# One core: product 0's masks made one a slot, in the slot of their piece, and the reciprocals of a batch ahead of the third weight tile

## The chip, the cores and the metric

The kernel runs on one core of a Trainium2 chip. The metric is device time in microseconds for one execution, the lower the better. Its engines are named here as the profile has them: PE is TensorE (PEld its weight loads), DVE is VectorE, ACT is ScalarE, POOL is GpSimd, and SP is SyncE, which issues DMAs only (SPq in a timeline). Each engine runs its own list of instructions in order, and the lists meet at semaphores.

## The reference

Two graph layers over x of 8 batches, 2048 nodes, 128 features, with one adjacency matrix of 2048 x 2048.

```python
# layer 0: Chebyshev convolution, both hop chains with the same adjacency
h = relu(layernorm(x))
x1 = h @ adj;  x2 = 2 * (x1 @ adj) - h          # einsum over nodes
x = x + relu(concat(h, x1, x2, x1, x2) @ Theta1 + bias)
# layer 1: attention over the nonzeros of adj
h = relu(layernorm(x)) @ w
e = leaky_relu((h @ a_src)[:, :, None] + (h @ a_dst)[:, None, :], 0.2)
x = x + softmax(where(adj > 0, e, -inf)) @ h
```

## The kernel before

**Layer 0** is 14 products (two halves of the batches, seven block products each), and a product is 16 chunks of the adjacency, numbered c = 0 to 223. A chunk is a piece of 128 x 512 values. The program of each engine is written as a loop over slots s: TensorE multiplies chunk s in its slot s, and the other engines do in their slot s what is due then. Slots are places in the five lists, not times: an engine may be in an earlier or later slot than TensorE. During the first 32 slots the 32 jobs of layer 0's input side run too. Job j loads a tile of x (`load_x`), takes statistics and norms on VectorE (`stats_a`, `norms`), normalises on ScalarE (`deviation`, `normalise`), is transposed on TensorE, copied to `ht` on ScalarE (`copy_ht`), rounded to its high part on GpSimd (`high_h`) and subtracted to its low part on VectorE (`low_h`), and is projected by TensorE. The projection's results are taken by ScalarE (`keep_z2`, `stage_z1`) and VectorE (`stage_z0`), and GpSimd stores them (`store_z`).

In slot s stand: on TensorE chunk s, the transposes of job s+3, the projection of job s+2. On ScalarE `copy_ht(s+2)`, then `keep_z2(s+1)`, `stage_z1(s+1)`, the high part of chunk s+3 (`high`), `high_part`, `normalise(s+4)`, `deviation(s+5)`. On VectorE `stage_z0(s+1)`, `norms(s+4)`, `low_h(s+2)`, the low part of chunk s+3, `low_part`, `stats_a(s+6)`. On GpSimd `high_h(s+2)`, `store_z(s)`, then masks. The lists of the statements before slot 1 hold the same for the first jobs. When a product ends, ScalarE copies it out of PSUM (`copy_product`, four in slot 8 and four in slot 16), and `high_part(1, k)` stands at the end of ScalarE's slots 9 to 16.

**The masks** (adjacency > 0, for layer 1) are made on GpSimd from the raw pieces of products 0, 4, 8 and 10. SyncE turns each by a transposing DMA (`turn_mask`, L452) and stores it two steps later (`store_mask`, L460). SyncE's loop runs over c; step c issues in this order:

```python
load_x(j)           # the job with project_slot(j) == c - 1, that is j = c + 1
turn_mask(c - 3)    # waits for mask_ready
store_mask(c - 5)
load_chunk(c)
```

so that behind `turn_mask(s)` come `store_mask(s-2)`, `load_chunk(s+3)` and `load_x(s+5)`. There are four tiles for x and a ring of six for raw chunks.

**Layer 1** takes the 8 batches in turn. VectorE makes 16 weight tiles of 128 x 2048 for a batch (L1106, four buffers), TensorE multiplies each with g in 16 column blocks (L1400) that fill six PSUM banks, three blocks a bank. At the end of a batch (`finish`) VectorE takes the reciprocals of the denominators bank by bank (L1128), ScalarE divides (L908, which frees the bank for the next batch), and VectorE adds the sum to x1 (L1137). Three weight tiles of the next batch stand ahead of `finish` and the fourth behind it.

Of the kernel before, what the change touches and what calls it, by code (L numbers as in the profile page):

```python
# [27 lines left out]
ALU = mybir.AluOpType  # L28
# [5 lines left out]
B, N, D = 8, 2048, 128  # L34
HB = B // 2
W = HB * D
NT = N // P
# [4 lines left out]
NW = 4  # L42
NG = NT // NW
PER = 3
NB = -(-NT // PER)
GC = D + 1
# [4 lines left out]
DMA = 16  # L51
# [15 lines left out]
CHUNKS = 2 * TILES  # L67
MT = 4
PRODUCTS = 14
LAST = PRODUCTS * CHUNKS  # L70
# [5 lines left out]
MASKS = {0: 0, 4: 1, 8: 2, 10: 3}  # L76
# [22 lines left out]
def project_slot(j):  # L99

    return j - 2


def done_slot(n, m):

    return n * CHUNKS + TILES * (m // MT + 1)


def closing_place(i):
# [69 lines left out]
def layers(nc, wide, ident, part_stored, x, adj, theta, bias, gw, a_src, a_dst, z_dram, s_dram, mt_dram, x1_dram, g_dram, ds_dram, pad_dram, out):  # L179

    ctx = ExitStack()
    with ctx:
        def sb(name, shape, dt=F32):
            return ctx.enter_context(nc.sbuf_tensor(name, shape, dt))

        def sem(name):
            return ctx.enter_context(nc.semaphore(name))
# [6 lines left out]
        scaled = sb("scaled", [P, NT, D])  # L194
# [36 lines left out]
        rden = sb("rden", [P, NT])  # L231
        top = sb("top", [2, 1])
        top_diag = sb("top_diag", [2, 2])
        ps = ctx.enter_context(nc.psum_tensor("ps", [P, 8, 512], F32))
# [6 lines left out]
        x1 = [x1_t[:, e] for e in range(2)]  # L241
# [72 lines left out]
        x1_in = [sem(f"x1_in{e}") for e in range(2)]  # L314
# [14 lines left out]
        w_used = sem("w_used")  # L329
        bank_done = sem("bank_done")  # L330
        bank_free = sem("bank_free")
        batch_out = sem("batch_out")
        part_out = sem("part_out")
        inv_done = sem("inv_done")
# [46 lines left out]
        def slot_uses(order, c):  # L381
            return order * (CHUNKS // Q) + c % CHUNKS // Q + 1
# [188 lines left out]
        def _(pool):  # L571
            def make_mask(c):

                n, q = c // CHUNKS, c % Q
                uses = slot_uses(MASKS[n], c)
                if n == APART:
                    pool.wait_ge(second_in[q], slot_uses(len(SUMS), c) * DMA)
                    a = second[:, q, :]
                else:
                    pool.wait_ge(a_in[c % RAW_RING], (c // RAW_RING + 1) * DMA)  # L580
                    a = a_raw[:, c % RAW_RING, :]
                if uses > 1:
                    pool.wait_ge(mask_turned[q], (uses - 1) * DMA)
                nc.gpsimd.tensor_scalar(mask[:, q, :], a, 0.0, None, ALU.is_gt).then_inc(mask_ready, 1)  # L584

            def make_sum(c):

                n, q = c // CHUNKS, c % Q
                pool.wait_ge(a_in[c % RAW_RING], (c // RAW_RING + 1) * DMA)
                pool.wait_ge(second_in[q], slot_uses(SUMS[n], c) * DMA)  # L590
                nc.gpsimd.tensor_tensor(a_raw[:, c % RAW_RING, :], a_raw[:, c % RAW_RING, :], second[:, q, :],  # L591
                                        ALU.add if n == 5 else ALU.subtract).then_inc(sum_ready, 1)
# [10 lines left out]
            def first_high(c):  # L603

                pool.wait_ge(a_in[c % RAW_RING], (c // RAW_RING + 1) * DMA)
                nc.gpsimd.tensor_copy(a_hi[:, c % Q].rearrange("p k c -> p (k c)"),
                                      a_raw[:, c % RAW_RING, :]).then_inc(first_hi, 1)

            def high_h(j):

                pool.wait_ge(ht_ready, j + 1)
                if j >= 2:
                    pool.wait_ge(projected, j - 1)
                nc.gpsimd.tensor_copy(h_hi[:, j % 2, :], ht[:, j % 2, :]).then_inc(ht_hi_ready, 1)

            def store_z(j):

                half, t = job_place(j)
                e = j % 2
                pool.wait_ge(z1_staged, j + 1)  # L620
                pool.dma_start(z_dram[half, 0, t], z_st[:, e, 0, :]).then_inc(z_out[0][e], DMA)
                pool.wait_ge(z0_staged, j + 1)
                pool.dma_start(z_dram[half, 1, t], z_st[:, e, 1, :]).then_inc(z_out[1][e], DMA)
# [39 lines left out]
            first_high(0)  # L663
            first_high(1)
            high_h(1)
            make_mask(0)
            first_high(2)
            make_mask(1)
            make_mask(2)
            high_h(2)  # L670
            store_z(0)
            for c in range(3, 6):
                make_mask(c)
            for s in range(1, LAST + NT):
                for j in range(JOBS):
                    if project_slot(j) == s:
                        high_h(j)
                for j in range(JOBS):
                    if project_slot(j) == s - 2:
                        store_z(j)  # L680
                if 0 <= s + 5 < LAST and (s + 5) // CHUNKS in MASKS:
                    make_mask(s + 5)
                if 0 <= s + 5 < LAST and (s + 5) // CHUNKS in SUMS:
                    make_sum(s + 5)
                for i in range(2 * JOBS):
                    if closing_slot(i) == s:
                        close(i)
                for v in range(JOBS):
                    if c_slot(v) == s - 3:
                        store_x1(v)  # L690
                    if c_slot(v) == s - 8:
                        store_c(v)
                if s == 200:
                    pool.wait_ge(projected, JOBS)
                    nc.gpsimd.memset(pad, 0.0).then_inc(pad_ready, 1)
                    pool.wait_ge(pad_ready, 1)
                    for e in range(2):
                        pool.dma_start(pad_dram[e], pad).then_inc(stored[e], DMA)
                if s == 210:
                    store_ds(0)  # L700
                if s == 228:
                    reduce_max(1, 1)
# [220 lines left out]
        def _(dve):  # L923
# [174 lines left out]
            def weights(i, e, jj, slots):  # L1098

                b = i * 2 + e  # L1100
                dve.wait_ge(t_ready, b + 1)
                dve.wait_ge(mt_in[jj], NW * DMA)
                for u in slots:

                    dve.wait_ge(w_used, b * NT + jj * NW + (u + 1))
                    nc.vector.scalar_tensor_tensor(wt[:, u, :], s_b[e], rq[:, e, 0, bass.ds(jj * NW + u, 1)],  # L1106
                                                   mt[:, jj * NW + u, :], ALU.max, ALU.mult).then_inc(w_ready, 1)

            def finish(i, e, last):


                b = i * 2 + e
                dve.wait_ge(x1_in[e], i * DMA + DMA)

                def add(k):

                    dve.wait_ge(bank_free, b * NB + (NB + k + 2))
                    tiles = slice(k * PER, min(NT, (k + 1) * PER))
                    nc.vector.tensor_tensor(x1[e][:, tiles], scaled[:, tiles, :], x1[e][:, tiles], ALU.add).then_inc(part_out, 1)

                for k in range(NB):
                    first, n = k * PER, min(PER, NT - k * PER)

                    if k < NB - 1:
                        dve.wait_ge(bank_done, b * (NB - 1) + (k + 1))
                    else:
                        dve.wait_ge(w_used, b * NT + (NT + NW))
                    nc.vector.reciprocal(rden[:, first:first + n],  # L1128
                                         ps[:, k, 0:n * GC].rearrange("p (n c) -> p n c", n=n)[:, :, D]).then_inc(inv_done, 1)
                    if last and k >= 1:  # L1130
                        add(k - 1)
                if last:
                    add(NB - 1)
                else:

                    dve.wait_ge(bank_free, b * NB + (2 * NB + 1))
                    nc.vector.tensor_tensor(x1[e], scaled[:, :, :], x1[e], ALU.add).then_inc(batch_out, 1)  # L1137

            def batch(i, e, last=False):

                nxt = (i, 1) if e == 0 else (i + 1, 0)
                weights(i, e, 1, range(NW))
                if not last:
                    own(*nxt)
                weights(i, e, 2, range(NW))
                if not last:
                    clip(*nxt)
                weights(i, e, NG - 1, range(NW))
                if not last:
                    scale(*nxt)  # L1150
                    weights(*nxt, 0, range(NW - 1))
                finish(i, e, last)
                if not last:
                    weights(*nxt, 0, range(NW - 1, NW))

            dve.sem_inc(batch_out, 2)
            nc.vector.memset(span[:, 1:2], 0.0).then_inc(span_done, 1)
# [46 lines left out]
            for s in range(1, LAST + NT):  # L1204
# [59 lines left out]
                for v in range(JOBS):  # L1264
                    if c_slot(v) == s - 2:
                        residual(v)
            weights(0, 1, 0, range(2, NW - 1))
            finish(0, 0, False)
            weights(0, 1, 0, range(NW - 1, NW))

            batch(0, 1)
            with dve.Fori(1, B // 2 - 1) as i:
# [393 lines left out]
```

## Time and profile before

| | |
|---|---|
| time, median of 3 runs | 1229.82 us (1229.69 to 1230.6) |
| the profiled execution's own time | 1228.0 us |
| its span in the trace | 1226.3 us |
| TensorE busy | 1213.8 us, 99% |
| VectorE, ScalarE, GpSimd busy | 936.2, 465.3, 400.6 us |
| mean DMA rate | 183 GB/s |

The span runs from the first to the last recorded instruction. Busy time is the union of an engine's instructions. Times of rows are from the start of the span, in us unless marked ns. What a busy share can't tell is which of the idle or hidden stretches an engine's neighbours depend on; the timelines by engine do.

### The profile page before, as it was taken

To read this page: it belongs to the slowest core of one execution; us is meant where nothing else is said; L and a number is where in the kernel's file an instruction comes from. 1 tells how busy PE (TensorE), PEld (TensorE's weight loads), DVE (VectorE), ACT (ScalarE), POOL (GpSimd) and SP (SyncE) were. 2 spreads that over 40 slices of the span, in tenths; PEclk is the share of its full clock that TensorE was granted. 3 is DMA by queue.
4 is the path that set the end of the run, shared out by engine and by line. 5 is a ranking of instruction groups with operands and counts; after the bars stand their busy time and mean duration, and the time that the engine had idled before them with its cause. 6 is when DMAs were issued, how large, how long until landed. Compare 5 with 4: busy or idle time off the path is not lost.

```text
span 1226.3 us, 21798 instructions
## 1 busy us (share of the span) xinstructions
PE 1213.8 (99%) x7972; PEld 1099.5 (90%) x7972; DVE 936.2 (76%) x1553; ACT 465.3 (38%) x1028; POOL 400.6 (33%) x412
## 2 busy tenths in 40 slices
PE   7999999999999999999999999999999999999998
PEld 7898988888888888888888889999999999999998
DVE  8767689977676667867698979977778777777774
ACT  6788663332332353652356774420101010101101
POOL 6642357565455585335034334110000000000000
PEclk9999999999999999999999999999999999999999
DMA  8986569989997699759668998413213140404011
GB/s 207 260 240 211 196 237 315 316 237 188 305 316 268 221 208 243 250 162 276 180 196 305 312 323 296 129 53 107 78 61 103 34 131 7 137 0 137 1 35 35
DMA packets 216788, 224.26 MB, mean 183 GB/s; under 512 B 79809, under 2 KB 148321, under 8 KB 215681
## 3 DMA queue, kind: packets, MB, share of 16 engines
q1 hardware_dynamic: 204432, 182.04, 51.7%
q0 software_dynamic: 12272, 41.18, 9.0%
q8 instruction: 44, 0.72, 0.2%
q14 instruction: 40, 0.32, 0.1%
HBM read 147.39 MB, written 67.39 MB: 175 GB/s over the span
## 4 chain that ended last, share of the span: by engine, by line
PE 96%; DVE 2%; issue 1%; POOL 1%; ACT 0%; DVEq 0%; POOLq 0%
PE ps L1400 37%; PE ps L1381 16%; PE ps L1383 16%; PE ps L1382 16%; PE ps L1334 2%; PE ps L1295 2%; PE ps L1306 2%; PE ps L1321 1%; PE ps L1322 1%; PE ps L1323 1%; PE ps L1474 1%; DVE h_lo L938 0%; DVE nmr L1031 0%; POOL mask L584 0%; DVE bst L995 0%
## 5 line engine op out<-in xcount | busy, mean ns | idle before, releaser
L1400 PE MATMUL ps<-g,wt 128*128 128x129 f32 (+1 forms) x4032 | 456.8, 276 | 0.0
L1400 PEld LDWEIGHTS ps<-g,wt 128*128 128x128 f32 x4032 | 454.0, 192 | 1.6 <-issue 0.2
L1381 PE MATMUL ps<-parts,a_hi 128*128 128x512 f32 x896 | 354.1, 395 | 0.2 <-DVE blocks L989 0.2
L1383 PE MATMUL ps<-parts,a_lo 128*128 128x512 f32 x896 | 349.1, 390 | 0.0
L1382 PE MATMUL ps<-parts,a_hi 128*128 128x512 f32 x896 | 349.1, 390 | 0.0
L931 DVE TENSOR_TENSOR a_lo<-a_raw,a_hi 128x512 fp32r<-128x512 f32 x224 | 196.0, 877 | 120.9 <-ACT a_hi L724 120.1
L724 ACT ACTIVATE a_hi<-a_raw 128x512 fp32r<-128x512 f32 x221 | 139.5, 631 | 279.1 <-PE ps L1383 272.5
L1383 PEld LDWEIGHTS ps<-parts,a_lo 128*128 128x128 f32 x896 | 168.2, 188 | 35.8
L1381 PEld LDWEIGHTS ps<-parts,a_hi 128*128 128x128 f32 x896 | 168.4, 188 | 33.3 <-DVE blocks L989 0.9
L1382 PEld LDWEIGHTS ps<-parts,a_hi 128*128 128x128 f32 x896 | 168.5, 188 | 32.2
L1106 DVE SCALAR_TENSOR_TENSOR wt<-a_raw,rq,mt 128x2048 f32<-128x2048 f32 x64 | 149.4, 2350 | 44.1 <-PE ps L1400 44.1
L1106 DVE SCALAR_TENSOR_TENSOR wt<-s_b,rq,mt 128x2048 f32<-128x2048 f32 x64 | 149.3, 2346 | 29.8 <-PE ps L1400 29.7
L601 POOL TENSOR_TENSOR blocks<-blocks,zin 128x512 f32<-128x512 f32 x64 | 92.3, 1443 | 79.8 <-DVE blocks L984 34.6
L745 ACT ACTIVATE h<-xt,nmr,rstd 128x128 f32<-128x128 f32 x256 | 105.3, 485 | 21.5 <-DVE nmr L1031 21.2
L944 DVE TENSOR_TENSOR parts<-blocks,parts 128x512 fp32r<-128x512 f32 x112 | 97.9, 874 | 19.7 <-ACT parts L787 19.7
L591 POOL TENSOR_TENSOR a_raw<-a_raw,xt 128x512 f32<-128x512 f32 x64 | 90.7, 1418 | 65.7 <-DMA xt<-sum_scratch 36.9
L908 ACT ACTIVATE scaled<-ps,rden 128x128 f32<-128x128 f32 x128 | 34.4, 410 | 181.8 <-DVE rden L1128 181.8
L655 POOL DMA_DIRECT2D out<-x_t x7 | 8.2, 1178 | 285.6 <-DVE x_t L1137 238.1
L584 POOL TENSOR_SCALAR mask<-a_raw 128x512 bf16<-128x512 f32 x48 | 76.8, 1604 | 28.2 <-DMA a_raw<-in_adj 27.5
L787 ACT ACTIVATE parts<-blocks 128x512 fp32r<-128x512 f32 x112 | 69.4, 620 | 1.3 <-DVE blocks L956 1.3
L814 ACT ACTIVATE rq<-g,dm 128x16 f32<-128x16 f32 x8 | 2.6, 323 | 171.5 <-DVE dm L1083 171.5
L995 DVE BATCH_NORM_STATS2 bst<-xt 128x6 f32<-128x128 f32 x256 | 55.5, 279 | 1.9 <-DMA xt<-in_x 0.7
(112 smaller groups left out, 1042.9 us busy)
## 6 DMA issues: line engine op xcount, KB each, us to landing
a_raw<-in_adj SPq DMA_DIRECT2D x160, 256.0 KB, 4.1
xt<-in_x SPq DMA_DIRECT2D x64, 256.0 KB, 4.1
z_scratch<-z_st POOLq DMA_DIRECT2D x64, 256.0 KB, 3.8
zin<-z_scratch SPq DMA_DIRECT2D x64, 256.0 KB, 4.1
sum_scratch<-a_raw SPq DMA_DIRECT2D x64, 256.0 KB, 4.2
a_raw<-sum_scratch SPq DMA_DIRECT2D x64, 256.0 KB, 4.3
xt<-in_adj SPq DMA_DIRECT2D x48, 256.0 KB, 4.7
g<-g_scratch SPq DMA_DIRECT2D x8, 1040.0 KB, 6.8
```

Source lines behind the costliest of these rows:

```text
L584: nc.gpsimd.tensor_scalar(mask[:, q, :], a, 0.0, None, ALU.is_gt).then_inc(mask_ready, 1)
L591: nc.gpsimd.tensor_tensor(a_raw[:, c % RAW_RING, :], a_raw[:, c % RAW_RING, :], second[:, q, :], ALU.add if n == 5 else ALU.subtract).then ...
L601: nc.gpsimd.tensor_tensor(tile, tile, zin[:, s, :], ALU.add).then_inc(closed, 1)
L724: nc.scalar.activation(a_hi[:, q].rearrange("p k c -> p (k c)"), a_raw[:, c % RAW_RING, :], ACT.Copy).then_inc(hi_ready, 1)
L745: done = nc.scalar.activation(h[:, j % 2, D * b:D * (b + 1)], xt[:, s, b, :], ACT.Relu, bias=nmr[:, s, b:b + 1], scale=rstd[:, s, b:b + 1])
L931: nc.vector.tensor_tensor(a_lo[:, q].rearrange("p k c -> p (k c)"), a_raw[:, c % RAW_RING, :], a_hi[:, q].rearrange("p k c -> p (k c)").bi ...
L944: nc.vector.tensor_tensor(parts[:, k, 1, :], factor_tile(n, k), parts[:, k, 0, :].bitcast(F32), ALU.subtract).then_inc(part_ready, 1)
L1106: nc.vector.scalar_tensor_tensor(wt[:, u, :], s_b[e], rq[:, e, 0, bass.ds(jj * NW + u, 1)], mt[:, jj * NW + u, :], ALU.max, ALU.mult).then ...
L1381: nc.tensor.matmul(acc(n, m), a_hi[:, q, mm, :], hi, start=k == 0, stop=False)
L1382: nc.tensor.matmul(acc(n, m), a_hi[:, q, mm, :], lo, start=False, stop=False)
L1383: last = nc.tensor.matmul(acc(n, m), a_lo[:, q, mm, :], hi, start=False, stop=k == TILES - 1)
L1400: last = nc.tensor.matmul(ps[:, t // PER, col:col + GC], wt[:, u, P * t:P * (t + 1)], g[e][:, jj * NW + u, 0:GC], start=opens, stop=True, ...
```

## The change

The masks of product 0 were made five slots ahead (masks 0 to 5 before slot 1, then mask s+5 in slot s). Now mask 0 stands before slot 1 and mask s in slot s, for s to 15. The masks of the other three products stay five slots ahead. In `finish` the reciprocals of all six banks stand ahead of the third weight tile of the next batch, the sum between the third and the fourth, and the wait for x1 is at the sum and no more at the first reciprocal. The last batch is as it was. SyncE's, ScalarE's and TensorE's lists don't change.

```diff
+def mask_slot(c):
+
+    return c if c < CHUNKS else c - 5
...
             high_h(1)
-            make_mask(0)
             first_high(2)
-            make_mask(1)
-            make_mask(2)
             high_h(2)
             store_z(0)
-            for c in range(3, 6):
-                make_mask(c)
+            make_mask(0)
             for s in range(1, LAST + NT):
...
                     if project_slot(j) == s - 2:
                         store_z(j)
-                if 0 <= s + 5 < LAST and (s + 5) // CHUNKS in MASKS:
-                    make_mask(s + 5)
+                for c in range(1, LAST):
+                    if c // CHUNKS in MASKS and mask_slot(c) == s:
+                        make_mask(c)
...
-            def finish(i, e, last):
+            def invert(i, e, k):
 
                 b = i * 2 + e
+                first, n = k * PER, min(PER, NT - k * PER)
+                if k < NB - 1:
+                    dve.wait_ge(bank_done, b * (NB - 1) + (k + 1))
+                else:
+                    dve.wait_ge(w_used, b * NT + (NT + NW))
+                nc.vector.reciprocal(rden[:, first:first + n],
+                                     ps[:, k, 0:n * GC].rearrange("p (n c) -> p n c", n=n)[:, :, D]).then_inc(inv_done, 1)
...
+            def add_batch(i, e):
+
                 dve.wait_ge(x1_in[e], i * DMA + DMA)
...
+                dve.wait_ge(bank_free, (i * 2 + e) * NB + (2 * NB + 1))
+                nc.vector.tensor_tensor(x1[e], scaled[:, :, :], x1[e], ALU.add).then_inc(batch_out, 1)
+
+            def finish(i, e, nxt):
 
                 for k in range(NB):
...
+                    invert(i, e, k)
+                weights(*nxt, 0, range(NW - 2, NW - 1))
+                add_batch(i, e)
+                weights(*nxt, 0, range(NW - 1, NW))
...
-                if not last:
+                if last:
+                    finish_last(i, e)
+                else:
                     scale(*nxt)
-                    weights(*nxt, 0, range(NW - 1))
-                finish(i, e, last)
-                if not last:
-                    weights(*nxt, 0, range(NW - 1, NW))
+                    weights(*nxt, 0, range(NW - 2))
+                    finish(i, e, nxt)
```

GpSimd's list before, from `high_h(2)` on (`CAST h_hi` is `high_h`, the two DMAs are `store_z`, `mask<-a_raw` is a mask; the masks here are 3, 4 and 5, then 6 in slot 1):

```order
L614 CAST h_hi<-ht 128x512 [waits projected,ht_ready]
L621 DMA z_scratch<-z_st 128x512 [waits z1_staged]
L623 DMA z_scratch<-z_st 128x512 [waits z0_staged]
L584 TENSOR_SCALAR mask<-a_raw 128x512 [waits a_in3]
L584 TENSOR_SCALAR mask<-a_raw 128x512 [waits mask_turned0,a_in4]
L584 TENSOR_SCALAR mask<-a_raw 128x512 [waits mask_turned1,a_in5]
L614 CAST h_hi<-ht 128x512 [waits projected,ht_ready]
L621 DMA z_scratch<-z_st 128x512 [waits z1_staged]
L623 DMA z_scratch<-z_st 128x512 [waits z0_staged]
L584 TENSOR_SCALAR mask<-a_raw 128x512 [waits mask_turned2,a_in0]
```

The same place of the change, again from `high_h(2)` on (masks 0 and 1):

```order
L619 CAST h_hi<-ht 128x512 [waits projected,ht_ready]
L626 DMA z_scratch<-z_st 128x512 [waits z1_staged]
L628 DMA z_scratch<-z_st 128x512 [waits z0_staged]
L589 TENSOR_SCALAR mask<-a_raw 128x512 [waits a_in0]
L619 CAST h_hi<-ht 128x512 [waits projected,ht_ready]
L626 DMA z_scratch<-z_st 128x512 [waits z1_staged]
L628 DMA z_scratch<-z_st 128x512 [waits z0_staged]
L589 TENSOR_SCALAR mask<-a_raw 128x512 [waits a_in1]
```

Mask 1 stood ahead of `high_h(2)` and stands now behind `high_h(3)`; mask 6 stood there and comes five slots later.

SyncE's list, which is the same in both (rows of before), from the turn of mask 1 to the load of job 8:

```order
L452 DMA_TRANSPOSE mask_t<-mask 128x4x128 [waits mask_ready]
L428 DMA a_raw<-in_adj 128x512
L403 DMA xt<-in_x 128x4x128 [waits h_ready]
L452 DMA_TRANSPOSE mask_t<-mask 128x4x128 [waits mask_ready]
L460 DMA mask_scratch<-mask_t 128x4x128 [waits mask_turned0]
L428 DMA a_raw<-in_adj 128x512
L403 DMA xt<-in_x 128x4x128 [waits h_ready]
L452 DMA_TRANSPOSE mask_t<-mask 128x4x128 [waits mask_ready]
L460 DMA mask_scratch<-mask_t 128x4x128 [waits mask_turned1]
L428 DMA a_raw<-in_adj 128x512 [waits mask_ready,split_ready]
L403 DMA xt<-in_x 128x4x128 [waits h_ready]
```

Nothing moved here: each load of x stands behind the turn of a mask.

VectorE's list at the end of batch 0 before, from the first weight tiles of batch 1 (x3: tiles 1 to 3) to its fourth:

```order
L1106 SCALAR_TENSOR_TENSOR wt<-a_raw,rq,mt 128x2048 [waits w_used,mt_in0,t_ready] x3
L1128 RECIPROCAL rden<-ps 128x3 [waits bank_done,x1_in0]
L1128 RECIPROCAL rden<-ps 128x3 [waits bank_done] x4
L1128 RECIPROCAL rden<-ps 128x1 [waits w_used]
L1137 TENSOR_TENSOR x_t<-scaled,x_t 128x2048 [waits bank_free]
L1106 SCALAR_TENSOR_TENSOR wt<-a_raw,rq,mt 128x2048 [waits w_used,mt_in0,t_ready]
```

The same place of the change:

```order
L1108 SCALAR_TENSOR_TENSOR wt<-a_raw,rq,mt 128x2048 [waits w_used,mt_in0,t_ready] x2
L1119 RECIPROCAL rden<-ps 128x3 [waits bank_done] x5
L1119 RECIPROCAL rden<-ps 128x1 [waits w_used]
L1108 SCALAR_TENSOR_TENSOR wt<-a_raw,rq,mt 128x2048 [waits w_used,mt_in0,t_ready]
L1132 TENSOR_TENSOR x_t<-scaled,x_t 128x2048 [waits bank_free,x1_in0]
L1108 SCALAR_TENSOR_TENSOR wt<-a_raw,rq,mt 128x2048 [waits w_used,mt_in0,t_ready]
```

The third tile moved behind the reciprocals and ahead of the sum.

## Rows read from the trace of the kernel before

**Rows 1.** The page: span, TensorE's busy time, the chain by engine.
```profile
span 1226.3 us, 21798 instructions
PE 1213.8 (99%) x7972; PEld 1099.5 (90%) x7972; DVE 936.2 (76%) x1553; ACT 465.3 (38%) x1028; POOL 400.6 (33%) x412
...
PE 96%; DVE 2%; issue 1%; POOL 1%; ACT 0%; DVEq 0%; POOLq 0%
```

**Rows 2.** Timeline of TensorE, product 0: start us, us, engine, line, operation.
```profile
35.41 0.36 PE L1321 MATMUL ps<-t_hi,h_hi 128*128 128x256 f32 x1
...
36.92 0.40 PE L1381 MATMUL ps<-parts,a_hi 128*128 128x512 f32 x1
...
42.43 0.40 PE L1381 MATMUL ps<-parts,a_hi 128*128 128x512 f32 x1
...
108.51 0.40 PE L1381 MATMUL ps<-parts,a_hi 128*128 128x512 f32 x1
```

**Rows 3.** Timeline of SyncE's issues, product 0.
```profile
29.93 0.37 SPq L403 DMA_DIRECT2D xt<-in_x  x1
...
36.90 1.19 SPq L452 DMA_TRANSPOSE mask_t<-mask  x1
...
38.81 0.45 SPq L428 DMA_DIRECT2D a_raw<-in_adj  x1
```

**Rows 4.** Timeline of VectorE: statistics of job 8, low_h, statistics of job 9.
```profile
36.38 0.86 DVE L995 BATCH_NORM_STATS2 bst<-xt 128x6 f32<-128x128 f32 x4
...
38.45 0.68 DVE L938 TENSOR_TENSOR h_lo<-ht,h_hi 128x512 fp32r<-128x512 f32 x1
...
40.67 0.86 DVE L995 BATCH_NORM_STATS2 bst<-xt 128x6 f32<-128x128 f32 x4
```

**Rows 5.** Timeline of ScalarE, slots 5 to 10.
```profile
50.15 1.65 ACT L745 ACTIVATE h<-xt,nmr,rstd 128x128 f32<-128x128 f32 x4
...
51.87 0.59 ACT L754 ACTIVATE ht<-ps 128x512 f32<-128x512 f32 x1
...
62.37 2.04 ACT L730 ACTIVATE blocks<-ps 128x512 f32<-128x512 f32 x4
64.28 0.62 ACT L754 ACTIVATE ht<-ps 128x512 f32<-128x512 f32 x1
...
73.39 0.61 ACT L787 ACTIVATE parts<-blocks 128x512 fp32r<-128x512 f32 x1
73.91 0.58 ACT L754 ACTIVATE ht<-ps 128x512 f32<-128x512 f32 x1
```

**Rows 6.** Timeline of GpSimd: masks 3 and 4, and slot 6.
```profile
21.41 3.45 POOL L584 TENSOR_SCALAR mask<-a_raw 128x512 bf16<-128x512 f32 x2
...
52.52 0.61 POOL L614 CAST h_hi<-ht 128x512 fp32r<-128x512 f32 x1 [2.22 <-ACT ht L754]
...
54.26 1.51 POOL L584 TENSOR_SCALAR mask<-a_raw 128x512 bf16<-128x512 f32 x1
```

**Rows 7.** Landing of x's tiles: the tile's view, 0 to 200 us; the page.
```profile
DMA to landing us min/median/max: 2.6/3.3/6.3
...
xt<-in_x SPq DMA_DIRECT2D x64, 256.0 KB, 4.1
```

**Rows 8.** Timelines of VectorE and ScalarE at a border of batches.
```profile
868.03 2.35 DVE L1106 SCALAR_TENSOR_TENSOR wt<-s_b,rq,mt 128x2048 f32<-128x2048 f32 x1 [0.33 <-PE ps L1400]
871.61 2.35 DVE L1106 SCALAR_TENSOR_TENSOR wt<-s_b,rq,mt 128x2048 f32<-128x2048 f32 x1 [1.22 <-PE ps L1400]
873.88 0.59 DVE L1128 RECIPROCAL rden<-ps 128x3 f32<-128x3 f32 x4
...
890.10 2.35 DVE L1106 SCALAR_TENSOR_TENSOR wt<-s_b,rq,mt 128x2048 f32<-128x2048 f32 x1 [0.34 <-PE ps L1400]
...
874.14 4.25 ACT L908 ACTIVATE scaled<-ps,rden 128x128 f32<-128x128 f32 x16 [21.51 <-DVE rden L1128]
```

**Rows 9.** Stretch 5 to 10 us: length, busy us of each engine, granted clock, DMA.
```profile
5.00:10.00 5.00, 3.24 (x25) 2.84 (x24) 3.61 (x22) 3.67 (x10) 0.32 (x2) 1.00 0.84 241
```

More of the change, by code:

```diff
@@ L1113, in finish, with add_bank @@
+            def add_bank(i, e, k):
+                dve.wait_ge(bank_free, (i * 2 + e) * NB + (NB + k + 2))
+                tiles = slice(k * PER, min(NT, (k + 1) * PER))
+                nc.vector.tensor_tensor(x1[e][:, tiles], scaled[:, tiles, :], x1[e][:, tiles], ALU.add).then_inc(part_out, 1)
+            def add_batch(i, e):
                 dve.wait_ge(x1_in[e], i * DMA + DMA)
[L1115 to L1119, printed above, removed]
+                dve.wait_ge(bank_free, (i * 2 + e) * NB + (2 * NB + 1))
+                nc.vector.tensor_tensor(x1[e], scaled[:, :, :], x1[e], ALU.add).then_inc(batch_out, 1)
@@ L1121, in finish @@
+            def finish(i, e, nxt):
                 for k in range(NB):
[L1122 to L1137, printed above, removed]
+                    invert(i, e, k)
+                weights(*nxt, 0, range(NW - 2, NW - 1))
+                add_batch(i, e)
+                weights(*nxt, 0, range(NW - 1, NW))
@@ L1139, in batch, with finish_last @@
+            def finish_last(i, e):
+                dve.wait_ge(x1_in[e], i * DMA + DMA)
+                for k in range(NB):
+                    invert(i, e, k)
+                    if k >= 1:
+                        add_bank(i, e, k - 1)
+                add_bank(i, e, NB - 1)
             def batch(i, e, last=False):
@@ L1266, in _ @@
                         residual(v)
-            weights(0, 1, 0, range(2, NW - 1))
-            finish(0, 0, False)
-            weights(0, 1, 0, range(NW - 1, NW))
+            finish(0, 0, (0, 1))
             batch(0, 1)
```

## The prediction

> **What bounds the kernel now.** I read the page first: TensorE is busy 1213.8 of 1226.3 us and the chain that ended last is 96% TensorE [rows 1]. No time can be won except from its 12.5 idle us, and most time added elsewhere is hidden; so the question is whether an edit makes TensorE wait. Then the timelines of the first product, engine by engine. A slot of it (four groups of three products of 512 columns, then one job's transposes and projections) takes 36.92 to 42.43, that is 5.51 us, and product 1 opens at 108.51 [rows 2]. TensorE has nearly no wait there. Everybody else runs along with slack, and the reader is to see where that slack is: the load of job 9 is issued at 29.93 [rows 3], while VectorE takes job 9's statistics at 40.67, after those of job 8 at 36.38 [rows 4]. That is some 10 us ahead, two slots.
>
> **Part 1, the masks.** Nothing is added or removed: 16 masks of 1.5 us stay, GpSimd is not the bound, and by busy time this edit costs nothing. What it moves is who waits. The list of SyncE is unchanged, and in it load_x(s+5) stands behind turn_mask(s), which waits for mask s. Before, mask s was made in GpSimd's slot s-5; now it is in slot s. GpSimd's slot s begins with high_h(s+2), which waits for ScalarE's copy of ht in ScalarE's slot s. But VectorE wants job s+5 in its slot s-1 (stats_a), ahead of all it does in slot s. So a transfer that was two slots early is now issued at least a slot late. What stands behind that wait on VectorE is stage_z0(s+1), norms(s+4) and low_h(s+2); TensorE's projection of slot s waits for the first and the last, and ScalarE's normalise(s+4) for the second. ScalarE copies the next ht only after that normalise. This closes a ring: copy of ht, high_h, mask, turn, load of x, statistics, norms, normalise, next copy of ht. It holds in every slot from 2 to 15, and no engine can run ahead of it.
>
> One turn of the ring, from the start of the copy of ht, call it C(s):
> - C to the start of high_h is 51.87 to 52.52, 0.65 us [rows 5, 6]. Then the cast, the two z stores and the mask: 52.52 to 54.26 + 1.51 = 55.77, 3.25 us [rows 6].
> - 0.03 us to the wake of SyncE (my allowance). Turn, store_mask(s-2), load_chunk(s+3) go ahead of the load of x: 36.90 to 38.81 is 1.91, the chunk's issue 0.45 [rows 3], with gaps 2.45 us.
> - Landing of x: L. In this part of the kernel it was 2.6 to 6.3 us, median 3.3; over the whole run the median is 4.1 [rows 7]. I take 3.3: the loads now come 2.5 us after the z stores rather than among them, and the queues have over twice the time for the same bytes. The other side, that x now stands right behind a transposing transfer and a chunk, gives 4.1. I keep 2.6 and 4.1 as ends.
> - Statistics, stage_z0 and norms: from 36.38 to low_h at 38.45, 2.07 us [rows 4]; with the tail of norms and the hand-over to ScalarE 2.2.
> - normalise and deviation to the next copy: 50.15 to 51.87, 1.72 us [rows 5].
>
> Sum: 0.65 + 3.25 + 0.03 + 2.45 + 3.3 + 2.2 + 1.72 = 13.6 us a slot in place of 5.51. The chunk's own load is no worse: it is issued 0.5 us earlier and needs two operations of ScalarE (about 1 us) before normalise, where x needs 2.2.
>
> The start: high_h(2) and store_z(0) stay where they are. The first mask then starts where the one after store_z(0) starts now, 21.41 [rows 6], and ends 22.9. Turn, load of job 5 issued 24.2, landed 27.5, statistics, deviation(5): C(1) = 29.0. Then mask 1 at 29.0 + 3.9 = 32.9, turn and chunk 4 (no store yet) 1.9, landing 3.3, 2.2, 1.72: C(2) = 42.0. From there 13 turns of 13.61 to C(15): 176.9. Two things that hide now are added, because they are queued ahead of the next copy of ht on ScalarE: the four copies of product 0 in slot 8, 62.37 to 64.28, 1.9 us, and product 1's high parts, one a slot in slots 9 to 14, 73.39 to 73.91, 6 x 0.52 = 3.1 us [rows 5]. C(15) = 42.0 + 176.9 + 1.9 + 3.1 = 223.9. In slot 15 low_h ends after 0.65 + 3.25 + 0.03 + 2.45 + 3.3 = 9.7 to the landing of job 20 and 36.38 to 38.45 + 0.68, 2.75, of VectorE [rows 4], then TensorE's projections 35.41 to 36.92, 1.5, and waking [rows 2]: 14.2 us in all. So product 1 opens at 238.1 rather than 108.51: **129.6 us later**. From slot 16 no mask stands before a load, SyncE issues three loads in a row, and TensorE is the bound again. It has no slack later, so nothing is given back.
>
> A rule of the Trainium skill bears on L: "DMA: Bandwidth & Descriptors", Anatomy of one DMA, gives about 2.0 us fixed and then bytes at 436 GB/s, an estimate of 2.6 us for 256 KB. The trace's least, 2.6, agrees, its median of 3.3 does not; by the page alone the sum would be 16 x 0.7 = 11 us less. The same section says that a semaphore wait is done by the issuing sequencer before dispatch, so a waiting turn holds back every load behind it.
>
> **Part 2, the end of a batch.** Reciprocals now stand ahead of the third weight tile, the sum behind it. Before, the third tile runs 871.61 to 873.96, the reciprocals start at 873.88 and ScalarE's division at 874.14, though TensorE's last tile began at 871.6 [rows 8]. ScalarE frees a bank of three column blocks in 0.8 us (16 blocks take 4.25), TensorE enters one every 0.67 us (3 of the 16 parts of 3.57), so it catches up by the fifth bank: free at 874.14 + 15 x 0.266 = 878.1, wanted at 871.61 + 3.57 + 12 x 0.223 = 877.9. The trace hides such short waits in modelled ends, but the releases show them: a tile apart is 868.03 to 871.61, 3.58; over the border 871.61 to 890.10 is 18.49 for five tiles, where five at 3.58 are 17.90 [rows 8]. So 0.59 us are lost at each of seven borders, 4.1 us. After: division starts about 872.5 and leads by over 1 us, third weight tile 875.4 to 877.7 against 882.3 when wanted, sum to 880.0, fourth tile to 882.4 against 885.9. I take the whole 4.1, since ScalarE's lead lies within 0.2 us of what the fifth bank needs; the other end is 0, if the 0.59 are instruction handling. The added order costs nothing while those 3 to 4 us of cover stand.
>
> **Sum.** The profiled execution took 1228.0 us (span 1226.3 and 1.7 around it); 1228.0 + 129.6 - 4.1 = 1353.5. It was 1.8 under the median of the runs, 1229.82, so **1355**.
>
> **The rivals.**
> - The clock. TensorE would now stand idle 13.6 - 5.5 = 8.1 us in each slot. In the trace the granted clock was 1.00 even where the engine was busy 3.24 of 5 us [rows 9], but it never waited as long. If it falls to 1.2 GHz after each wait, a slot's products take 11 us rather than 5.5, still under 13.6, so the ring doesn't feel it; only once, at the opening of product 1, projections and the first slot come later by about 1.5 + 0.9 + 2.8 = 5 us: 1360. The Trainium skill, "TensorE: Matmul & The Clock Gate", Part 1, says that an idle TensorE falls to 1.2 GHz; by that rule this is the case that comes.
> - Late once only: the loads shift by one distance and all engines settle in step. Then the delay is what C(2) shows, 42.0 against 51.87 - 4 x 5.51 = 29.8: 1228.0 + 12.2 - 4.1 + 1.8 = 1238. For it: GpSimd has 3.25 us of work in a slot of 5.51 and could catch up. Against: its slot opens with a wait for ScalarE's slot, which waits for the load.
> - Faster. The early masks hold GpSimd at the start, two of them 3.45 us ahead of the next high_h [rows 6], and TensorE's projections wait for that. If loads of x still came in time, that and the borders give 1229.8 - 3.4 - 4.1 = 1222. It decides at one point: job s+5 must land before VectorE's slot s-1 reaches it, by about 40.7 for job 9; by rows it is issued no sooner than 47, mask 4 being made in slot 4, whose copy of ht stands at 51.87 - 2 x 5.51 = 40.85, and 6.4 us of the ring lie between.
> - A turn of other length than my ends: another wait in the ring (contention of the transposing transfers, L of 5 to 6 us, gives 1380 to 1400), or an overlap I missed.
>
> **How the numbers follow.** 1355 with full clock 0.60, the clock rival 0.20, a turn outside my ends 0.12, late once 0.05, faster 0.03. The ends of L move 16 landings: -11 and +13. Without the border gain it is 4 more, with the low clock 5 more. So from 1344, and 4 less for my allowances, 1340, to 1355 + 13 + 4 + 5 = 1377, say 1378, and the two small cases on the far side stay outside. A measurement here tells about 0.2%, 2.5 us, from no change: faster 0.03, within 0.01, slower 0.96.
>
> **What would show it.** Right: SyncE's queue waits mainly for the mask, VectorE's statistics wait for the transfer of x, copies of ht stand about 13.6 us apart up to slot 15 and 5.5 after; product 1's first matmul near 238; no reciprocal behind the third tile, borders 17.9 us for five tiles. Wrong: copies of ht 5.5 us apart after one jump (late once), or no TensorE wait in the first 100 us. Most at risk is L, which counts 16 times.

## The result, and the profile after

The changed kernel takes 1365.21 us (median of 4 runs, 1364.14 to 1365.24) against 1229.9 us: the ratio is 1.110, with a 95% interval of 1.109 to 1.112. The forecast was 1355, range 1340 to 1378. The profiled execution has a span of 1362.4 us, 136.1 more than before.

The page: span, busy times, the granted clock of TensorE in 40 slices of 34 us, and the chain that ended last (compare [rows 1]).

```profile
span 1362.4 us, 21804 instructions
...
PE 1243.8 (91%) x7972; PEld 1128.0 (83%) x7972; DVE 930.5 (68%) x1553; ACT 468.7 (34%) x1028; POOL 405.5 (30%) x412
...
PEclk9777777899999999999999999999999999999999
...
PE 81%; DMA 5%; DVE 4%; POOL 3%; SPq 3%; ACT 2%; issue 2%; DVEq 0%; POOLq 0%; ACTq 0%
```

TensorE has gone from 99% busy to 91%, and a chain that was nearly all TensorE now passes through a transfer, VectorE, GpSimd and SyncE's issues. Of TensorE's 118.6 idle us (1362.4 less 1243.8) most lie in one wait. The waits of the first 260 us (us in total, times, longest) name the links:

```profile
POOL h_hi L619 <- ACT ht L756: 188.7, 19, 14.0
DVE bst L997 <- DMA xt<-in_x: 157.0, 18, 12.7
...
PE ps L1316 <- DVE z_st L1045: 105.8, 16, 10.2
```

and SyncE's own waits the one that is missing:

```profile
SPq L457 <- POOL mask L589: 183.2, 16, 13.1
```

Sixteen turns wait for sixteen masks, VectorE's statistics wait for x behind them, TensorE's projection for VectorE. The critical chain of one slot shows the whole ring (start, us, what), from one copy of ht to the next:

```profile
55.63 0.49 ACT ht L756
...
56.18 0.61 POOL h_hi L619
56.79 0.55 POOL z_scratch L626
...
57.91 1.52 POOL mask L589
59.43 0.02 issue
59.44 1.19 SPq L457
...
60.68 0.58 SPq L465
...
61.38 0.43 SPq L433
...
61.85 3.88 DMA xt<-in_x
...
65.75 0.89 DVE bst L997 x4
...
67.04 0.57 DVE z_st L1045
...
67.73 0.17 DVE nmr L1033
...
68.33 1.25 ACT h L747 x3
69.58 0.19 ACT sd L738
69.76 0.49 ACT ht L756
```

One turn is 69.76 - 55.63 = 14.13 us, where [rows 2] had 5.51. Read it against the terms of the forecast. The chain counts a copy of ht from some 0.1 us later than ScalarE's timeline does (55.63 and 69.76 against 55.54 and 69.67), so both ends are taken from the timeline here, as in the forecast: to high_h 0.64, to the mask's end 3.25, to SyncE 0.02, SyncE's three issues 2.41, landing 3.88, statistics to normalise 2.2, normalise (67.93) to the copy 1.74. All but the landing are within 0.05 us of what the forecast took from [rows 3 to 6].

ScalarE's copies of ht in its timeline, slots 2, 3, 8, 9, 10, 15, 16 and 17:

```profile
41.40 0.57 ACT L756 ACTIVATE ht<-ps 128x512 f32<-128x512 f32 x1
...
55.54 0.57 ACT L756 ACTIVATE ht<-ps 128x512 f32<-128x512 f32 x1
...
128.21 0.60 ACT L756 ACTIVATE ht<-ps 128x512 f32<-128x512 f32 x1
...
142.34 0.57 ACT L756 ACTIVATE ht<-ps 128x512 f32<-128x512 f32 x1
...
157.27 0.58 ACT L756 ACTIVATE ht<-ps 128x512 f32<-128x512 f32 x1
...
231.54 0.58 ACT L756 ACTIVATE ht<-ps 128x512 f32<-128x512 f32 x1
...
248.81 0.60 ACT L756 ACTIVATE ht<-ps 128x512 f32<-128x512 f32 x1
...
253.01 0.60 ACT L756 ACTIVATE ht<-ps 128x512 f32<-128x512 f32 x1
```

The ring runs up to slot 15 and then stops at once: 4.2 us to slot 17. Product 1 opens in TensorE's timeline (its last late projection, then its first two chunks):

```profile
244.47 2.05 PE L1316 MATMUL ps<-t_cat,ht 128*128 128x128 f32 x8 [7.06 <-DVE z_st L1045]
...
248.62 0.39 PE L1391 MATMUL ps<-parts,a_hi 128*128 128x512 f32 x1
...
254.12 0.40 PE L1391 MATMUL ps<-parts,a_hi 128*128 128x512 f32 x1
```

It opens at 248.62, not at 108.51 [rows 2]: 140.1 us later. What follows takes 1362.4 - 248.62 = 1113.8 us against 1226.3 - 108.51 = 1117.8, so 4.0 less. 140.1 - 4.0 = 136.1: the two parts are all of the difference.

The 4.0 are at the borders of batches. VectorE's timeline there (in brackets the idle time before and who ended it):

```profile
950.34 2.35 DVE L1108 SCALAR_TENSOR_TENSOR wt<-a_raw,rq,mt 128x2048 f32<-128x2048 f32 x1 [2.12 <-PE ps L1410]
954.60 0.18 DVE L1119 RECIPROCAL rden<-ps 128x3 f32<-128x3 f32 x1 [1.90 <-PE ps L1410]
...
957.61 2.35 DVE L1108 SCALAR_TENSOR_TENSOR wt<-a_raw,rq,mt 128x2048 f32<-128x2048 f32 x1
959.88 2.28 DVE L1132 TENSOR_TENSOR x_t<-scaled,x_t 128x2048 f32<-128x2048 f32 x1
...
971.80 2.35 DVE L1108 SCALAR_TENSOR_TENSOR wt<-a_raw,rq,mt 128x2048 f32<-128x2048 f32 x1 [0.58 <-PE ps L1410]
```

The first row starts as TensorE ends its third tile from the last, the last row as it ends the fourth of the new batch: 21.46 us for six tiles, 3.58 each, nothing lost. In [rows 8] it was 18.49 for five, 0.59 over. Reciprocals now begin 0.7 us into TensorE's last tile rather than 2.3, as bank 0 closes.

### The profile page after: what moved, and what is told of

The parts are those of the page before. It is cut to its first block, busy times and chain, and to the rows that moved or that the text cites. A ratio compares the mean times of both kernels' runs of the same rounds, so it can differ in the third digit from the quotient of the medians.

```text
span 1362.4 us, 21804 instructions
## 1 busy us (share of the span) xinstructions
PE 1243.8 (91%) x7972; PEld 1128.0 (83%) x7972; DVE 930.5 (68%) x1553; ACT 468.7 (34%) x1028; POOL 405.5 (30%) x412
## 3 DMA queue, kind: packets, MB, share of 16 engines
q0 software_dynamic: 12272, 41.18, 7.9%
## 4 chain that ended last, share of the span: by engine, by line
PE 81%; DMA 5%; DVE 4%; POOL 3%; SPq 3%; ACT 2%; issue 2%; DVEq 0%; POOLq 0%; ACTq 0%
PE ps L1410 33%; PE ps L1393 14%; PE ps L1391 14%; PE ps L1392 14%; DMA xt<-in_x 5%; PE ps L1344 2%; POOL mask L589 2%; PE ps L1305 1%; SPq L457 1%; PE ps L1316 1%; DVE bst L997 1%; ACT h L747 1%; DVE z_st L1045 1%; PE ps L1331 1%; POOL h_hi L619 1%
## 5 line engine op out<-in xcount | busy, mean ns | idle before, releaser
L933 DVE TENSOR_TENSOR a_lo<-a_raw,a_hi 128x512 fp32r<-128x512 f32 x224 | 192.7, 862 | 123.9 <-ACT a_hi L726 123.2
L1316 PE MATMUL ps<-t_cat,ht 128*128 128x128 f32 x256 | 48.8, 352 | 106.5 <-DVE z_st L1045 105.8
L1316 PEld LDWEIGHTS ps<-t_cat,ht 128*128 128x128 f32 x256 | 43.4, 255 | 110.1 <-issue 109.0
L946 DVE TENSOR_TENSOR parts<-blocks,parts 128x512 fp32r<-128x512 f32 x112 | 94.0, 839 | 17.8 <-ACT parts L789 17.8
L619 POOL CAST h_hi<-ht 128x512 fp32r<-128x512 f32 x32 | 21.2, 662 | 224.4 <-ACT ht L756 224.2
```

The source lines that it names most:

```text
L933: nc.vector.tensor_tensor(a_lo[:, q].rearrange("p k c -> p (k c)"), a_raw[:, c % RAW_RING, :], a_hi[:, q].rearrange("p k c -> p (k c)").bi ...
L946: nc.vector.tensor_tensor(parts[:, k, 1, :], factor_tile(n, k), parts[:, k, 0, :].bitcast(F32), ALU.subtract).then_inc(part_ready, 1)
L1316: nc.tensor.matmul(ps[:, PS_Z0, D * b:D * (b + 1)], ht[:, j % 2, D * b:D * (b + 1)], t_cat[:, 2, :], start=True, stop=True)
```

## The experiments

Nine kernels ran, one of them (turn_late) twice, in three sets, each set beside the kernel before on the same chip. The ratio is to the kernel before in the same set; kernels of different sets are best compared by it. The changed kernel's row is the result above.

| kernel | median us | ratio, 95% interval |
|---|---|---|
| changed | 1365.21 | 1.1101 (1.1086 to 1.1116) |
| recip_only | 1224.38 | 0.9964 (0.9951 to 0.9976) |
| masks_only | 1368.64 | 1.1131 (1.1115 to 1.1147) |
| ahead1 | 1258.88 | 1.0240 (1.0222 to 1.0257) |
| ahead2 | 1229.87 | 1.0006 (0.9997 to 1.0014) |
| turn_late | 1222.02 | 0.9941 (0.9927 to 0.9954) |
| x_first | 1344.04 | 1.0937 (1.0921 to 1.0954) |
| no_turn | 1343.13 | 1.0927 (1.0910 to 1.0944) |
| turn_one_later | 1257.51 | 1.0234 (1.0219 to 1.0250) |
| turn_late_two | 1222.23 | 0.9949 (0.9935 to 0.9962) |
| turn_late_again | 1222.19 | 0.9946 (0.9932 to 0.9959) |

**The two parts apart.** recip_only is the changed kernel with the old places of the masks:

```diff
-                for c in range(1, LAST):
-                    if c // CHUNKS in MASKS and mask_slot(c) == s:
-                        make_mask(c)
+                if 0 <= s + 5 < LAST and (s + 5) // CHUNKS in MASKS:
+                    make_mask(s + 5)
```

and the old order of masks and first pieces ahead of slot 1. masks_only is the reverse: the old `finish`, the new places.

> The kernel before with the new end of a batch alone (reciprocals ahead of the third weight tile, sum behind it). Bank theory: the 0.59 us lost at each of seven borders were TensorE waiting for ScalarE to free banks, and they go: 1229.9 - 4.1 = 1225.8 us, five tiles over a border 17.9 us apart. Rival, instruction handling at the border: the loss stays and the time is 1229.9.

> The kernel before with product 0's masks in the slot of their piece alone. Ring theory: the whole loss is here and the border gain is missing, so 1365.2 + 4.1 = 1369 us. Rival, the two parts hinder or help each other: clearly off 1369, by 4 us or more.

Measured 1224.38 and 1368.64. The new end of a batch alone gains 4.4 us by its ratio (0.36% of 1229). Without it the changed kernel takes 3.4 us more, which agrees within the intervals. So no sign is seen that the parts help or hinder each other. In recip_only the border looks as in the changed kernel: ScalarE divides from 872.27, and VectorE is released 21.44 us apart over six tiles (its timeline):

```profile
867.75 2.35 DVE L1111 SCALAR_TENSOR_TENSOR wt<-s_b,rq,mt 128x2048 f32<-128x2048 f32 x1 [0.33 <-PE ps L1413]
...
889.19 2.35 DVE L1111 SCALAR_TENSOR_TENSOR wt<-s_b,rq,mt 128x2048 f32<-128x2048 f32 x1 [0.58 <-PE ps L1413]
```

The 0.59 went with the earlier reciprocals, so instruction handling as its reason is out. TensorE's short waits for a bank are in no trace as such; they are inferred from these releases.

**How far ahead a mask must be.** In the changed kernel, one and two slots ahead (for one; `- 2` and `range(3)` for two):

```diff
-    return c if c < CHUNKS else c - 5
+    return c - 1 if c < CHUNKS else c - 5
...
-            make_mask(0)
+            for c in range(2):
+                make_mask(c)
```

> The changed kernel with product 0's masks one slot ahead of their piece (masks 0 and 1 before slot 1, then mask s+1 in slot s). Ring theory: the same turn of 14.1 us then serves two slots, 7.1 us a slot against the 5.5 that TensorE needs, so over 13 slots some 20 us more than before, with the start and the rows added on ScalarE 25 to 30, and 4 less at the borders: about 1254, between 1245 and 1262. Rival, late once (a fixed lag): about 1238. Rival, a slot costs 14 us whenever a mask is not five slots ahead: 1360.

> The changed kernel with product 0's masks two slots ahead of their piece. Ring theory: a turn of 14.1 us serves three slots, 4.7 us a slot, under the 5.5 of TensorE; the ring no longer sets the time, and there is only some lateness of 0 to 3 us at the start: 1226 to 1230. Rival, a fixed cost per slot of lateness: about a fifth less than the change's loss for each slot, 1310.

Measured 1258.88 and 1229.87, both inside. One turn of the ring now serves two slots, as the copies of ht in slots 5, 6 and 7 of ahead1 show (timeline of ScalarE):

```profile
59.81 0.58 ACT L757 ACTIVATE ht<-ps 128x512 f32<-128x512 f32 x1
66.54 0.60 ACT L757 ACTIVATE ht<-ps 128x512 f32<-128x512 f32 x1
74.06 0.58 ACT L757 ACTIVATE ht<-ps 128x512 f32<-128x512 f32 x1
```

From the first to the third is 14.25 us, where the changed kernel takes 14.13 for one slot. From slot 2 to slot 16 two slots take 14.1 to 18.1 us, (146.09 - 34.31) / 7 = 16.0 on the mean, against (248.81 - 41.40) / 14 = 14.8 for one slot in the changed kernel: the ring is stretched by 1.2 us, but not doubled. The traces show parts of the stretch. The four copies of a product, about 1.9 us in slot 8 and again in slot 16, fall on seven turns and not on fourteen. Two of the landings on the chain took 4.5 us. And the longest pair, from slot 4 to slot 6, holds a projection at 1.2 GHz: it took 4.4 us (57.91 to 62.31) where 34.52 to 36.92 in the kernel before is 2.4, and ScalarE waited for it before it could go on to the next copy. How the 1.2 us divides among these was not worked out.

A fixed cost for every slot of lateness, or one delay and then step, would not give 34 us over recip_only for one slot ahead and 5 for two: a ring of nearly fixed length shared by more slots does. At two slots ahead, 4.7 us a slot, it is under TensorE's 5.51. Of that loss of 5.5 us nearly all is there early: the copy of ht of slot 4 stands at 46.47, in recip_only at 41.18.

**The other end of the distance.** If the loss is that a load of x stands behind a mask, moving the turns down SyncE's list must cure it with the masks left where the change put them. turn_late:

```diff
+                if 0 <= c - 6 < CHUNKS:
+                    turn_mask(c - 6)
...
+                if 0 <= c - 8 < CHUNKS:
+                    store_mask(c - 8)
```

for product 0, in place of c - 3 and c - 5 (the load of chunk c stays in step c); turn_one_later has c - 4 and c - 6.

> The changed kernel, its masks in the slot of their piece, but with product 0's turns and stores three steps later in SyncE's list (turn in step s+6, store in s+8), so that the load of job s+5 no longer stands behind mask s. Ring theory: the ring then spans five copies of ht, 14.1 / 4 = 3.5 us a slot or less, and all of the loss goes: 1221 to 1226, with the run of the new batch end alone at 1224.4; up to 1 us better than that, since the first copy of ht of job 2 came 1.0 us earlier in the changed kernel. Rival, GpSimd's late masks themselves are what is waited for (ring of raw chunks): still above 1240.

> The changed kernel, masks in the slot of their piece, with product 0's turns and stores one step later in SyncE's list (turn in step s+4), so that the load of job s+6, not s+5, stands behind mask s. Ring theory: only the distance between the mask's place in GpSimd's list and the load's place in SyncE's list counts, so this is the same as masks one slot ahead, 1258.9 measured: 1252 to 1264. Rival, GpSimd's place matters by itself: clearly off, as with 1365 or 1222.

Measured 1222.02 (1222.19 when run again) and 1257.51. The late masks cost nothing by themselves; the loss was in what SyncE had queued behind them. And one step later in SyncE's list is worth the same as one slot earlier in GpSimd's, 1257.5 and 1258.9: at this distance only how far the two places are apart counts.

**What the ring is made of.** x_first issues the load of job s+5 right behind the turn, ahead of the store and the chunk:

```diff
                 turn_mask(c - 3)
+                if c < CHUNKS + 3:
+                    load_x(c + 2)
```

The issues of jobs 5 to 20 move up in this way; the later ones stay where they were. no_turn keeps SyncE's wait but leaves out the transposing transfer, and stores `mask` where `mask_t` stood; GpSimd, which waited for the turn before it used a mask's buffer again, waits for the store instead.

> The changed kernel with the load of job s+5 moved in SyncE's list from behind to ahead of store_mask(s-2) and load_chunk(s+3), right behind the turn of mask s. Ring theory: the turn of the ring falls by those two issues, 1.17 us, to 12.96 if the landing stays 3.9 us: 16 times 1.17 is 19 less, 1347. If x then lands in 3.3, as predicted, 1338; if the transposing transfer ahead of it fills the queues and the landing grows to 4.5, 1356. Rival, chunks bound: no change, 1365.

> The changed kernel without the transposing transfers of product 0: SyncE still waits for each mask at the same place, but stores it as it is (this part of the mask that layer 1 reads is then not transposed within its blocks). The wait, the store, the chunk and the load of x stay. Ring theory: the issue of the turn, 1.24 us, goes out of the ring, 16 x 1.24 = 20 less, 1345, if landing stays 3.9; if the transposing transfer is what makes x land 0.6 us later than predicted, 10 less still, 1335. Rival, the transposing transfers themselves are the loss: near 1230.

Measured 1344.04 and 1343.13, both nearest to "landing unchanged" (1347 and 1345), x_first between that and the 1338 of a landing of 3.3. The traces say more. In x_first x does land faster: the median of its landings from 60 to 230 us is

```profile
DMA to landing us min/median/max: 3.1/3.3/6.2
```

where the changed kernel has, in the same stretch,

```profile
DMA to landing us min/median/max: 3.8/3.9/4.4
```

but part of the gain is lost, since the chunk, now issued last, holds up ScalarE. One turn of x_first, in its timelines of SyncE, VectorE and ScalarE:

```profile
57.41 1.19 SPq L457 DMA_TRANSPOSE mask_t<-mask  x1
58.65 0.58 SPq L408 DMA_DIRECT2D xt<-in_x  x1
...
59.90 0.43 SPq L433 DMA_DIRECT2D a_raw<-in_adj  x1
...
70.22 1.19 SPq L457 DMA_TRANSPOSE mask_t<-mask  x1
...
62.08 0.87 DVE L1001 BATCH_NORM_STATS2 bst<-xt 128x6 f32<-128x128 f32 x4 [8.99 <-DMA xt<-in_x]
...
63.53 0.63 ACT L730 ACTIVATE a_hi<-a_raw 128x512 fp32r<-128x512 f32 x1 [6.66 <-DMA a_raw<-in_adj]
...
64.59 1.64 ACT L751 ACTIVATE h<-xt,nmr,rstd 128x128 f32<-128x128 f32 x4
```

The turn is 70.22 - 57.41 = 12.81 us, 1.3 less than 14.13. The store's and the chunk's issues are no longer ahead of x: from the start of the turn to the load of x it is 1.24 us and not 2.41, 1.17 less. From there to the statistics it is 3.43 us and not 3.90, 0.5 less. 0.3 of that is lost again, as normalise could start at 62.08 + 2.2 = 64.3 by x, and starts at 64.6, behind ScalarE's a_hi (63.53) and the operation queued after it, which the chunk held up. The turns from slot 2 to slot 7 take 12.5 to 13.7 us, 13.1 on the mean; the two longest, 13.6 and 13.7, are those whose chunk took 4.4 and 4.5 us to land.

In no_turn, with no transposing transfer at all, x lands in 4.2 us (median, same stretch). So the extra 0.6 us of the changed kernel is not the transposing transfer. It is what is issued between that and x, the mask's store and the chunk. x_first moves x ahead of both and can't tell them apart, but the first turns can, as they have no store yet: the load of job 6 took 3.7 us in the changed kernel, and 3.7 in no_turn, half a microsecond behind the chunk, and 3.2 in x_first, ahead of it. So most of the 0.6 is the 256 KB of the chunk, and up to 0.2 may be the store. That rests on one load in each trace. Why x takes 4.2 us in no_turn and not 3.9 stays open. The rival that the transposing transfers themselves are the loss is out by 110 us.

**Where the last 2 us of turn_late come from.**

> The kernel with turns three steps later, and product 0's masks two slots ahead instead of in the slot of their piece (masks 0 to 2 before slot 1). It tells where the 2.4 us between 1222.0 and the new batch end alone, 1224.4, come from. If from GpSimd's masks that no longer stand ahead of high_h at the start, part of it is lost: 1223 to 1225. If from the loads of x that stand before the turns, nothing is lost: 1222.

> The kernel with turns three steps later once more, beside the one with masks two slots ahead, on the same chip: 1222.0, with the kernel before at 1229 to 1230.

Measured 1222.23 and 1222.19: the same. The two answers that the expectation set apart don't part here, since the masks of turn_late_two are done before `high_h(3)` is due. The timelines of GpSimd show what remains. In recip_only the `high_h` of slot 1 comes behind a mask that had waited for its chunk:

```profile
26.73 1.49 POOL L589 TENSOR_SCALAR mask<-a_raw 128x512 bf16<-128x512 f32 x1 [1.96 <-DMA a_raw<-in_adj]
28.16 0.61 POOL L619 CAST h_hi<-ht 128x512 fp32r<-128x512 f32 x1
```

and in turn_late it comes as soon as ht is there:

```profile
25.72 0.61 POOL L623 CAST h_hi<-ht 128x512 fp32r<-128x512 f32 x1 [3.13 <-ACT ht L760]
```

2.4 us earlier. TensorE's chunk of slot 2 then starts at 29.49, not 31.26, product 1 opens at 106.67, not 108.83, and the time is 2.2 us better (1224.4 to 1222.2). That is read from traces and was not tried by itself. The two kernels are from different sets, and the intervals of their ratios overlap, so that times alone don't show the 2.2 us. Against the kernel before, turning late is better by 0.5 to 0.6%, in three runs of two kernels and in two sets, and these are the fastest versions here.

## Why the prediction was right, and where it was off

- **Who waits.** This was right: the chain above is the ring as forecast, the turn waits for the mask 16 times, the first late statistics are those of job 5. ahead1 and turn_one_later came out as one ring over two slots, 14.1 to 18.1 and 14.2 to 17.5 us long, 16.0 and 15.6 on the mean; ahead2 and turn_late as one over three or more.
- **The size of a turn.** 13.6 forecast, 14.13 measured in slots 2 to 7. The term that failed is the landing of x: taken as 3.3, measured 3.9. The prediction named both signs (a freer queue, a place right behind a transposing transfer and a chunk) and let the first win; x_first and no_turn show the second, for the chunk and not for the transposing transfer. It counts in every turn. From slot 9 to 15 a turn was (231.54 - 142.34) / 6 = 14.9, forecast 13.6 + 0.5 = 14.1. The 0.5, product 1's high parts, came as forecast (0.52 us ahead of the copy on the chain); x took 4.0 us there on the mean, which is 0.7 of the 0.8.
- **The start.** C(2) at 41.4, forecast 42.0: `high_h(2)` came 1.0 us earlier (17.95, not 18.96), as no mask stands ahead of it. The prediction had it unmoved in its sum, though three masks had stood ahead of it. The longer landing took 0.4 back. So a miss at the start hid a little of the miss in L.
- **The opening of product 1.** 17.1 us after C(15), forecast 14.2: 1.2 from the landing of job 20's x (4.54 us), and 1.7 because TensorE did its projection almost all at 1.2 GHz (4.15 us from 244.47 to 248.62, where 34.52 to 36.92 before is 2.40).
- **Sum.** Product 1 opens 10.5 us later than forecast: -0.6 at C(2), +3.2 to C(8), +5.0 to C(15), +2.9 to the opening. So 1353.5 forecast for the profiled execution became 1364, and the border gain, 4.1 forecast and 4.0 measured, was right. The time lies inside the range because the range carried both a landing of 4.1 and the low clock.
- **The clock rival came, at a third of its price.** The forecast gave it a chance of 0.20, and 0.60 to the full clock, which did not hold. In the stretches 20 to 40 and 260 to 280 us (busy us of PE, PEld, DVE, ACT, POOL, then the granted clock):

```profile
20.00:40.00 20.00, 6.63 (x42) 5.61 (x42) 7.02 (x33) 6.64 (x16) 5.28 (x6) 0.75 0.34 105
260.00:280.00 20.00, 20.00 (x130) 17.87 (x129) 14.16 (x50) 14.89 (x36) 4.88 (x9) 1.00 0.55 195
```

TensorE waited 6.6 us in a slot on the mean (105.8 us in 16 waits), and its clock fell to 1.2 GHz (0.75 is a mean with the 2.4 GHz parts of each slot). It was back before the first chunk of product 1, whose matmuls are 0.39 us as before. The one-off was 1.7 us, not 5, as only the projection fell in the slow part. This bears out the Trainium skill ("TensorE: Matmul & The Clock Gate", Part 1), which says that an idle TensorE falls to 1.2 GHz.

That the ring doesn't feel the clock held for the changed kernel, but only just. In slots 11 and 14 the chain passes through the slow projection and the z store behind it, and the mask still started 2.4 us after the copy of ht, as in slot 3. In ahead1, where TensorE has less to spare, a slow projection did hold up ScalarE, as told above.

The Trainium skill ("DMA: Bandwidth & Descriptors", Anatomy of one DMA) gives a time for transfers that GpSimd issues, which makes an estimate of 2.6 us for 256 KB; these loads are SyncE's, and the medians shown here were above it, 3.3 to 4.2. The same section of the Trainium skill says that the issuing sequencer does the waiting, and SyncE's 183.2 us of waiting for masks agree.

Left open: why x took 4.2 to 4.5 us in slots 9, 14 and 15, why 4.2 on the median in no_turn, and how the 2.2 us of turn_late divide.

## What to carry to other kernels

Before an operation is moved later on an engine with time to spare, look at who waits for it in an in-order queue, and what stands behind that wait: here a wait for a mask held back a load that had nothing to do with it. If the held item feeds, through other engines, the place that opens the next turn, the delay repeats in every turn; a slot then takes about the length of the ring, divided by one more than the number of slots that the producer runs ahead (here 14.8 us by one for none ahead, and 16.0 us by two for one ahead). The loss is what that is over the bound engine's own slot, and it is nearly gone once it is under it. Moving the waiting item down its queue cured it here as well as moving the producer up did.

## What was not expected of the hardware

A load of 256 KB took 3.3 us to land when issued ahead of another of the same size (x_first), and 3.9 to 4.2 us when issued 0.5 us behind it and behind a mask's store. The DMA share was 0.33 to 0.38 over the ring, and 0.66 during the landing at 61.85 to 65.75 in the changed kernel, so the DMA engines were not full even then. Leaving out the transposing transfer ahead of the load did not shorten it (4.2 us in no_turn against 3.9).

TensorE's clock fell to 1.2 GHz in a ring that TensorE did not bound, and that cost 1.7 us of 136 there.
